# Causal attention: the mask of the odd heads added by VectorE in PSUM, with ScalarE's order and the routing rearranged

## What was changed

In the scores of stage 0, TensorE writes the mask under half 0 alone; half 1's products start their regions themselves, and VectorE adds the mask to that bank in place before its row maximum. ScalarE takes `exp` of half 1 after both copies of turned probabilities, where it stood between them. The turn of the former group's normalised rows (`tail_pe`, `tail_act`) goes behind `times_v`, and TensorE's wait for its copy goes one step later. Between stages, SP waits for the last store only in the last stage; `add_bias` and stage 2's `scale` get a wait for it. The early logits come at other places, in stage 4 in four portions. `choose` picks both experts from the shifted logits instead of the probabilities, so that the exponential runs beside it.

```diff
--- before.py
+++ after.py
@@ -148,7 +148,13 @@
 
 def all_stored(c, sp):
 
-    sp.wait_ge(c.y_stored, (c.n0 + NG) * 16 + 16)
+    if c.last:
+        sp.wait_ge(c.y_stored, (c.n0 + NG) * 16 + 16)
+
+
+def stored_before(c, engine):
+
+    engine.wait_ge(c.y_stored, (c.n0 + 1) * 16)
 
 
 def load_late(c, sp):
@@ -271,22 +278,21 @@
                 if s % 2 == 0:
                     pe.wait_ge(proj_copied, g * (G * CH) + (s // 2 * CH + 4 + 2))
                 pe.wait_ge(scores_shifted, g * (2 * S) + (2 * s + 3))
-                for half in range(2):
-                    mask = pe.matmul(score_bank[half][:, :], c.ident16[:, :], c.causal16[:, :], start=True, stop=False)
+                mask = pe.matmul(score_bank[0][:, :], c.ident16[:, :], c.causal16[:, :], start=True, stop=False)
                 if s == 2 * (G - 1):
                     mask.then_inc(c.xTs_used, 1)
                 for m in range(4):
                     for half in range(2):
                         rows, hp = slice(64 * half, 64 * half + 64), 4 * (s % 2) + m
                         last = pe.matmul(score_bank[half][:, m * P:(m + 1) * P], qT[rows, r, hp, :], kT[rows, r, hp, :],
-                                         start=False, stop=(m == 3))
+                                         start=(half == 1), stop=(half == 1 or m == 3))
                 last.then_inc(scores_done, 1)
 
             def transpose_probs(g, s, half, former):
                 q = 2 * s + half
                 pe.wait_ge(normed, g * (2 * S) + (q + 1))
                 pe.wait_ge(probsT_copied, g * (2 * S) + (q + 1))
-                if s == TAIL - 1 and half == 1 and former and not c.last:
+                if s == TAIL and half == 1 and former and not c.last:
                     pe.wait_ge(c.yT_copied, g + n0 + 1)
                 for m in range(4):
                     last = pe.transpose(probsT_bank[half][:, m * P:(m + 1) * P], probs[:, q % 4, m, :],
@@ -335,14 +341,14 @@
                     if before:
                         transpose_probs(g, s - 1, 0, former)
                     project_next(0, 3)
-                    if s == TAIL and former:
-                        pe.wait_ge(probsT_copied, g * (2 * S) + 2 * (s - 1) + 2 if before else g * (2 * S) + 2)
-                        tail_pe(c, pe, g - 1 + n0, probsT_bank[1])
                     if before:
                         transpose_probs(g, s - 1, 1, former)
                     project_next(1, 4)
                     if before:
                         times_v(g, s - 1)
+                    if s == TAIL and former:
+                        pe.wait_ge(probsT_copied, g * (2 * S) + 2 * (s - 1) + 4 if before else g * (2 * S) + 2)
+                        tail_pe(c, pe, g - 1 + n0, probsT_bank[1])
                     project_next(5)
 
             def first():
@@ -406,14 +412,14 @@
                     copy_next(2)
                     if before:
                         copy_probsT(g, s - 1, 0)
+                    copy_next(0, 3)
+                    if before:
+                        copy_probsT(g, s - 1, 1)
                     if now:
                         exp(g, s, 1)
-                    copy_next(0, 3)
+                    copy_next(1, 4, 5)
                     if s == TAIL and former:
                         tail_act(c, act, g - 1 + n0, probsT_bank[1])
-                    if before:
-                        copy_probsT(g, s - 1, 1)
-                    copy_next(1, 4, 5)
 
             def first():
                 for ch in range(CH):
@@ -429,6 +435,9 @@
                 dve.wait_ge(scores_done, g * S + (s + 1 + 3))
                 dve.wait_ge(transposed, g * (2 * S) + (q + 1))
                 src = score_bank[half][:, :].rearrange("p (m t) -> p m t", m=4)
+                if half == 1:
+                    dve.tensor_tensor(src, src, c.w["causal"][:, :].unsqueeze(1).broadcast_to([P, 4, P]), ALU.add)
+                    dve.drain()
                 dve.tensor_reduce(row_max[:, half, :], src, X, ALU.max)
                 dve.drain()
                 dve.tensor_tensor(probs[:, q % 4, :, :], src,
@@ -485,6 +494,8 @@
     FRONT = ["k", "q", "v"] if tempered else ["k", "v"]
     SIDE = [["k"], ["mlp0", "q"], ["mlp1", "mlp2", "mlp3"], ["v"]] if tempered else [[], ["k"], ["v"], []]
     BIASED, RESIDUAL, NORM, TAIL = ((2, 3), (3, 2), (3, 3), (3, 3)) if tempered else ((1, 2), (2, 0), (2, 1), (2, 3))
+    ROUTED = {(LAST, 1): range(0, c.early)} if tempered else \
+        {(LAST - 1, 1): range(0, 8), (LAST - 1, 2): range(8, 16), (LAST - 1, 3): range(16, 24), (LAST, 1): range(24, c.early)}
     sem, bank = c.sem, c.bank
     memory = ExitStack()
     sb = stage_memory(nc, memory)
@@ -680,6 +691,7 @@
 
             def add_bias(n):
                 rows = rows_of(c, n - n0)
+                stored_before(c, pool)
                 pool.tensor_tensor(rows, rows, w["bo"][:, :].unsqueeze(1).broadcast_to([P, G, P]),
                                    ALU.add).then_inc(xs_biased, 1)
 
@@ -814,11 +826,11 @@
                 for i, name in enumerate(FRONT):
                     project(0, name, i, i % 2)
 
-            def early_logits():
+            def early_logits(some):
 
                 pe.wait_ge(shift_done, B + 1)
-                pe.wait_ge(c.yT_copied, n0 + NG)
-                for b in range(c.early):
+                pe.wait_ge(c.yT_copied, n0 + some[-1] // G + 2)
+                for b in some:
                     pe.matmul(c.bank(0)[:, b * E:(b + 1) * E], c.xT_all[:, b * P:(b + 1) * P], c.router[:, :],
                               start=True, stop=True)
 
@@ -852,9 +864,9 @@
                         pe.wait_ge(outT_copied, at.at(j, TURN + 1) + 2 if values else B + 1)
                         if not values:
                             pe.wait_ge(c.yT_copied, n + 1)
-                        if at.k == LAST:
-                            early_logits()
                         tail_pe(c, pe, n, pv_bank)
+                    if (at.k, j) in ROUTED:
+                        early_logits(ROUTED[at.k, j])
 
             pe.wait_ge(zeros_set, 1)
             if not tempered:
@@ -1110,37 +1122,38 @@
         def spread(values):
             return values[:, :].unsqueeze(2).broadcast_to(wide)
 
-        def pick(values, out):
-
-            dve.tensor_reduce(best[:, :], values[:, :, :], X, ALU.max)
-            dve.drain()
-            dve.tensor_tensor(key[:, :, :], values[:, :, :], spread(best), ALU.is_equal)
-            dve.drain()
-            dve.tensor_tensor(key[:, :, :], key[:, :, :], order, ALU.mult)
-            dve.drain()
+        def first_of_equal(out):
+
             dve.tensor_reduce(best[:, :], key[:, :, :], X, ALU.max)
             dve.drain()
             dve.tensor_tensor(out[:, :, :], key[:, :, :], spread(best), ALU.is_equal)
             dve.drain()
 
+        shifted, w = self.shifted, self.w
         dve.wait_ge(self.logits_done, 1)
         dve.tensor_reduce(best[:, :], logits, X, ALU.max)
         dve.drain()
-        dve.tensor_tensor(self.shifted[:, :, :], logits, spread(best), ALU.subtract).then_inc(self.shift_done, 1)
+        dve.tensor_tensor(shifted[:, :, :], logits, spread(best), ALU.subtract).then_inc(self.shift_done, 1)
+        dve.drain()
+        dve.scalar_tensor_tensor(key[:, :, :], shifted[:, :, :], 0.0, order, ALU.is_equal, ALU.mult)
+        dve.drain()
+        first_of_equal(chosen)
+        dve.scalar_tensor_tensor(left[:, :, :], chosen[:, :, :], -3e38, shifted[:, :, :], ALU.mult, ALU.add)
+        dve.drain()
+        dve.tensor_reduce(best[:, :], left[:, :, :], X, ALU.max)
+        dve.drain()
+        dve.tensor_tensor(key[:, :, :], left[:, :, :], spread(best), ALU.is_equal)
+        dve.drain()
+        dve.tensor_tensor(key[:, :, :], key[:, :, :], order, ALU.mult)
         dve.wait_ge(self.exp_done, 1)
         dve.tensor_reduce(self.total[:, :], probs[:, :, :], X, ALU.add)
         dve.drain()
         dve.reciprocal(self.inverse[:, :], self.total[:, :])
+        first_of_equal(w)
+        dve.tensor_tensor(probs[:, :, :], probs[:, :, :], spread(self.inverse), ALU.mult)
+        dve.tensor_tensor(chosen[:, :, :], chosen[:, :, :], w[:, :, :], ALU.add)
         dve.drain()
-        dve.tensor_tensor(probs[:, :, :], probs[:, :, :], spread(self.inverse), ALU.mult)
-        dve.drain()
-        pick(probs, chosen)
-        dve.scalar_tensor_tensor(left[:, :, :], chosen[:, :, :], -2.0, probs[:, :, :], ALU.mult, ALU.add)
-        dve.drain()
-        pick(left, self.w)
-        dve.tensor_tensor(chosen[:, :, :], chosen[:, :, :], self.w[:, :, :], ALU.add)
-        dve.drain()
-        dve.tensor_tensor(self.w[:, :, :], probs[:, :, :], chosen[:, :, :], ALU.mult)
+        dve.tensor_tensor(w[:, :, :], probs[:, :, :], chosen[:, :, :], ALU.mult)
         dve.drain()
 
 
@@ -1230,6 +1243,8 @@
                 b, p = seq(g, j), g % 2
                 if j == 0 and g >= 2:
                     act.wait_ge(c.y_normed, g - 2 + n0 + 1)
```

(2 more changed lines are left out.)

## The computation

```python
# stage 0: 16 heads of 64
scores = einsum('bhsq,bhtq->bhst', q, k)
masked = where(triu(ones, k=1), -inf, scores)
weights = softmax(masked / sqrt(64), axis=-1)
out = einsum('bhst,bhtv->bhsv', weights, v)
x = layernorm(x + out.transpose(0, 2, 1, 3).reshape(b, s, -1) @ w_o.T)
# stages 2 and 5: routing over 8 experts
logits = x @ router_w.T
probs = softmax(logits, axis=-1)
topk_vals, topk_idx = top_k(probs, 2)
```

## The kernel as it stood

| what | before |
|---|---|
| median of 3 runs | 2060.69 us (2059.07 to 2062.99) |
| the profiled execution, its span | 2059.0 us, 2057.2 us |
| busy share of the span: TensorE, VectorE, ScalarE, GpSimd | 83%, 71%, 56%, 49% |
| 240 to 360 us (stage 0), of 120 us: TensorE, VectorE, ScalarE, GpSimd busy | 110.93, 67.92, 65.04, 32.56 |
| granted TensorE clock, 0 to 520 us | 1.00 |
| store of a group, from issue to landing | 2.3 us |

### Profiler output for the unedited kernel

The page is one execution under the profiler, slowest core; times in us unless marked ns, Lnnn a source line. Parts: engine busy times, 40 slices in busy tenths (PEclk is TensorE's granted clock), DMA queues, the critical chain, the costliest instruction groups (busy, mean ns, idle before and its releaser), DMA issues. The chain is left out here.

```text
span 2057.2 us, 32930 instructions
## 1 busy us (share of the span) xinstructions
PE 1701.2 (83%) x10810; PEld 1042.2 (51%) x10810; DVE 1460.2 (71%) x2147; ACT 1147.0 (56%) x1973; POOL 1003.7 (49%) x846
## 2 busy tenths in 40 slices
PE   6999999999657777776478898888975899889997
PEld 5777777777425555642223333333422566744443
DVE  3555665565499888344349999999995899666665
ACT  3555555555358887735465665566651567534444
POOL 1222222222237666714437777777675567424333
PEclk9999999999858786779789999999988899889999
DMA  4000000000000000000022101221021010000000
GB/s 143 11 12 15 10 15 10 10 15 11 12 7 4 18 8 11 6 11 21 21 83 82 68 29 79 87 87 67 26 87 46 12 39 27 17 1 11 5 10 15
DMA packets 30950, 64.32 MB, mean 31 GB/s; under 512 B 5319, under 2 KB 18068, under 8 KB 26644
## 3 DMA queue, kind: packets, MB, share of 16 engines
q1 hardware_dynamic: 30868, 63.26, 8.4%
HBM read 48.30 MB, written 2.36 MB: 25 GB/s over the span
## 5 line engine op out<-in xcount | busy, mean ns | idle before, releaser
L1769 POOL TENSOR_TENSOR m_state<-m_state,m_c_wide 128x512 f32<-128x512 f32 x256 | 335.1, 1333 | 133.9 <-DVE m_state L2036 133.9
L235 POOL TENSOR_TENSOR probs<-probs,row_inv 128x512 f32<-128x512 f32 x128 | 130.4, 1039 | 387.2 <-DVE row_inv L443 387.2
L2036 DVE TENSOR_TENSOR_SCAN m_state<-m_decay,psum 128x1024 f32<-128x1024 f32 x128 | 292.6, 2286 | 10.8
L1851 PE MATMUL psum<-m_state,w_ident 128*128 128x512 f32 x512 | 258.5, 627 | 9.6 <-POOL m_state L1769 9.1
L432 DVE TENSOR_REDUCE row_max<-psum 128x4 f32<-128x512 f32 x128 | 87.8, 686 | 201.8 <-PE psum L281 201.7
L1964 ACT ACTIVATE m_decay<-m_delta,m_minus_a 128x508 f32<-128x508 f32 x256 | 166.8, 709 | 112.8 <-DVE m_state L2036 76.2
L669 POOL TENSOR_TENSOR s_probs<-s_probs,s_row_inv 128x1232 f32<-128x1232 f32 x64 | 143.8, 2247 | 111.0 <-DVE s_row_inv L1025 110.9
L787 PE MATMUL psum<-w_ident,s_probs 128*77 128x128 f32 x1024 | 172.7, 313 | 25.6 <-POOL s_probs L669 14.4
L920 ACT ACTIVATE s_probsT<-psum 77x512 f32<-77x512 f32 x256 | 143.4, 588 | 58.0 <-PE psum L787 57.0
L787 PEld LDWEIGHTS psum<-w_ident,s_probs 128*77 128x77 f32 x1024 | 131.7, 168 | 77.8 <-issue 32.2
L376 ACT ACTIVATE probs<-probs 128x512 f32<-128x512 f32 x128 | 80.7, 631 | 155.4 <-DVE probs L434 155.4
(11 more groups left out here) (269 smaller groups left out, 3925.3 us busy)
## 6 DMA issues: line engine op xcount, KB each, us to landing
m_c_wide<-m_c_scratch SPq DMA_DIRECT2D x32, 1024.0 KB, 6.2
x_all<-ys SPq DMA_DIRECT2D x40, 256.0 KB, 2.3
ctxTs<-in_ctxT SPq DMA_DIRECT2D x16, 154.0 KB, 2.2
xTs<-in_xT SPq DMA_DIRECT2D x8, 256.0 KB, 2.7
xs<-in_x SPq DMA_DIRECT2D x8, 256.0 KB, 2.8
s_xT<-xT_all SPq DMA_DIRECT2D x8, 256.0 KB, 2.5
out<-ys SPq DMA_DIRECT2D x8, 256.0 KB, 2.3
w_f_w<-in_f_w SPq DMA_DIRECT2D x3, 512.0 KB
```

Source lines behind the costliest of these rows:

```text
L235: pool.tensor_tensor(probs[:, q % 4, :, :], probs[:, q % 4, :, :], row_inv[:, q % 4, :].unsqueeze(2).broadcast_to([P, 4, P]), ALU.mult).th ...
L1769: pool.tensor_tensor(state[:, k % R, i, :], state[:, k % R, i, :], c_wide[:, k // 2 * 2 + i, :], ALU.mult)\
L1851: last = pe.matmul(sum_bank[k % 2][:, :], c.w["ident"][:, :], state[:, k % R, i, :], start=False, stop=(k // 2 == NS // 2 - 1 and i == 1))
L2036: dve.tensor_tensor_scan(state[:, k % R, :, :].rearrange("p i c -> p (i c)"), decay[:, k % RD, :, :].rearrange("p i c -> p (i c)"), drive_ ...
```

## Expected

It took TensorE to pace stage 0, with VectorE's added pass fitting into its slack. The terms 17 + 16 + 12 + 13 - 5 = 53 us, off 2060.7, gave about 2008 us, range 1990 to 2032.

## Measured

Change in run time: -2.8%.

| what | before | after |
|---|---|---|
| median of 4 runs | 2059.88 us (2055.13 to 2062.99) | 2000.57 us (1998.85 to 2004.32) |
| ratio, with its 95% interval | | 0.9716 (0.9692 to 0.9741) |
| the profiled execution, its span | 2059.0 us, 2057.2 us | 1998.85 us, 1997.0 us |
| busy share: TensorE, VectorE, ScalarE, GpSimd | 83%, 71%, 56%, 49% | 84%, 75%, 57%, 50% |
| last residual of stage 0 (VectorE, L67) starts at | 540.71 us | 497.37 us |

The kernel became 59 us faster. In the two traces the spans differ by 60.2 us. When stage 0's last residual starts, 43.3 of them are there; the other 16.9 come later.

The account below looks back on a forecast made before the run.

Parts of the forecast that it names:

- TensorE paces the step, VectorE has 3.0 us of slack: Stage 0: TensorE busy 92% from 240 to 360 us; VectorE work is free while it fits into 3.0 us a step.
- The prediction's strongest way to the slower side: Stage 0: loop from scores closes on TensorE; added pass costs 48 us, waits stay, near 2085 us; slower has chance 0.04.
- One mask product less, 17 us: Stage 0 scores: one of two mask products per step goes, 0.27 us each, 17 us in 64 steps.
- Most of the wait before the product with v, 16 us, less 5 us for the added pass: Stage 0: 16 of 21 us waiting for turned probabilities goes; 5 us back for two LayerNorm steps per group.
- The wait for the former group's columns, 12 us: Stage 0: TensorE's 1.9 us a group wait for that copy, placed a step later, gives 12 us in seven groups.
- Outside stage 0, 13 us: Five stage ends without a 2.3 us store wait, shorter expert choices, logits off stage ends: 13 us together, without rows.

## Afterwards

### Why the prediction was right

The main cause of the 59 us is that TensorE, which paces stage 0, lost work and waits there: in three groups 17.45 us, of which 5.2 are mask products, 6.3 the wait for turned probabilities before the product with v and 5.6 the wait for the former group's columns. With stage 0 of the changed kernel and everything else as before, the time was 0.9781 of before, 45 us less. Most of that comes from the new order on ScalarE and the moved turn, and little from the mask: with both masks on TensorE again and all else of the change kept, the kernel took 2009.7 us and was still 49 us faster than before. No run has the new order on ScalarE alone. An estimate from the waits is 28 us: the 8.3 us in three groups that were gone in that run, which is 22 in eight, and the 0.9 us of the wait for columns in each of seven groups.

Point by point, each term of the sum by what it measured:

- **TensorE paces the step, VectorE has 3.0 us of slack: right, but only with the new order on ScalarE.** With the pass doubled, 15.1 us more of VectorE's time in three groups lengthened them by 3.1 us. With the exponential of half 1 put back ahead of the copies, the same single pass made the kernel 75 us slower, at 2075.3 us, and with the mask moved and nothing else the kernel before became 48 us slower, at 2104.0 us. The slack of an engine says nothing of the chain that runs through it: the row shift of half 1, its exponential and the copy behind it in ScalarE's order. The prediction's strongest way to the slower side, at 2085 us, had unreal slack too, and for the mask alone the slowdown comes. But it put the place elsewhere, at a loop through GpSimd that closes on the turning of the probabilities. In none of the eight traces does TensorE wait for GpSimd's result there between 60 and 480 us; it waits behind the turning, for its copy, before the product with v. Its 2085 us is no exact sum either: with 48 us for the pass and 17 off for the mask it is 2092, and 2079 with the 13 us outside stage 0.
- **One mask product less, 17 us: 14 us.** The two products overlap, and in three groups 5.2 us went, 0.22 us a step where 0.27 had been taken from one pair.
- **Most of the wait before the product with v, 16 us, less 5 us for the added pass: right in sum.** With both masks on TensorE and the rest of the change kept, this wait was gone in three groups (8.3 us, 22 us in all); VectorE's pass brings 2.0 us of it back, 5 us in all, in two steps of each group, next to the LayerNorm's work on VectorE. That is the 5 us that the prediction had put for these two steps. The net is 17 us where 11 had been put. What moving the mask to VectorE adds to the rest of the change is thus small: 4.4 us by the start of stage 0's last residual, 7 by the cut, 9 by the times, which include a difference in stage 1 that the mask does not touch.
- **The wait for the former group's columns, 12 us: it went, all of it.** But it was not the move's alone. With the turn back at its old place the wait was 1.0 us a group and not 1.9, and the kernel 8 us slower; the other half was the exponential ahead of that copy. With the row shift 0.78 us later and the old order kept, the same wait was 2.66 us instead of 1.88, which shows the same chain.
- **Outside stage 0, 13 us: right in size, wrong in how.** The term had no rows behind it. The stage ends were counted for the store's 2.3 us each. The one end read gives 0.6 us, since the copy of the last columns runs beside the store and ends 1.84 us after its issue; five such ends would give 3. The choice of experts gives 2.0 us in each of two stages, and the logits that no longer stand in front of the last turn of stage 4 give 6.0 less about 2.5. Together that is some 10 us.

The terms as measured add up to 14 + 17 + 13 + 10 = 54 us, against 53 in the sum. That they meet so closely is in part luck: the mask and the parts outside stage 0 were put 3 us too high each, and the net of the wait 6 us too low. The time itself fell 59 us, 6 more than the sum. In the two traces stage 0 gives 43.3 us where the sum had 40, and the rest 16.9 where it had 13. Of that rest 4.8 us lie in stage 1 (here from its first row maximum to the first maximum of stage 2), whose instructions the change leaves as they were but for the place of the logits at its end: the profiled execution of after took 331.4 us for it, that of before 336.2. Four other kernels with the changed stage 1 took 336.0 to 338.3, so this is not the change. Whether the unprofiled runs of after had it as well stays open.

The added pass took 0.69 us in the traces. The Trainium skill, VectorE: DVE Perf Modes, says under "Why PSUM operands drop a tier" that an fp32 operation with a PSUM operand runs at the engine's single rate. The trace agrees as far as it goes: the pass in place in PSUM, the row shift out of PSUM and the maximum all take 0.69 us for 512 columns, and a maximum over 1232 columns in PSUM takes 1.44 us in stage 1, so a further column costs 1.04 ns whatever the fixed part. It does not show PSUM as the slower place, for the sums over fp32 in SBUF took 0.68 and 1.43 us for the same widths.

### What to carry to other kernels

Before work is moved onto an engine with slack, follow what it delays: if a third engine, in order, holds the busiest engine's next input behind the delayed result, the move costs most of its length there, whatever the slack (here the waits grew by 0.64 us a step for a row shift that came 0.78 us later). Move that engine's late work behind the copy first, and the same move is nearly free. The two edits are worth trying apart as well as together: here the pass alone made the kernel 48 us slower, while the reordering and the moved turn, without the pass, gave most of the gain. A wait at the end of a stage is worth only the time by which it outlasts the other work that ends there, not its own length.

### What the runs showed of the hardware

TensorE's granted clock fell where its waits grew only a little. In the kernel before it waited up to 0.9 us a step for turned probabilities and 1.9 us a group for the former group's columns, and the granted clock stayed at 1.00, which is 2.4 GHz. With the mask moved and nothing else the waits were up to 1.7 and 2.7 us, and in two groups of three the products behind the longer one ran at the lower level, 1.2 GHz. Timeline and windows of that kernel:

```profile
267.37 0.63 PE L291 MATMUL psum<-w_ident,probs 128*128 128x128 f32 x4 [2.65 <-ACT xT_all L132]
...
269.31 1.98 PE L304 MATMUL psum<-probsT,v 128*64 128x128 f32 x16
```

```profile
261.66:266.66 5.00, 3.06 (x28) 2.70 (x26) 4.37 (x8) 2.17 (x6) 0.14 (x1) 1.00 0.00 0
266.66:271.66 5.00, 4.29 (x29) 3.42 (x29) 0.53 (x2) 2.09 (x5) 1.90 (x2) 0.66 0.00 0
271.66:276.66 5.00, 5.00 (x50) 4.80 (x50) 3.41 (x6) 1.87 (x4) 0.00 (x0) 1.00 0.00 0
```

The sixteen products with v took 1.98 us there and 1.09 elsewhere, and the granted clock was 0.66 for that stretch and 1.00 on both sides. It did not happen in every group: of the three in the cut, the middle one had the same wait, 2.66 us, kept 1.00 and took 68.8 us; its neighbours had 0.96 and took 71.1 and 71.2, each with a second slow stretch about its start (0.66 over 250 to 255 us and over 391 to 396), behind waits of at most 1.7 us. With the change complete but the exponential ahead of the copies, TensorE waited up to 1.7 us in every step, and the clock stayed at 1.00 in the three groups of its cut but was 0.79 over 92 to 100 us and 0.83 over 176 to 186. Behind the first 60 us of stage 0 a lower clock came only in these two kernels, whose waits were the longest; that the waits bring it, and what decides whether a given one does, stays open. The Trainium skill, TensorE: Matmul & The Clock Gate, describes under "HAM oscillation — how this bites in real kernels" a loop in which every wait puts the array back to the lower clock. This trace agrees in that the clock falls behind a wait, but the same wait did so in one group and not in the next.

Stage 1, with the same instructions but for the place of the logits, took from 331.4 to 338.5 us in eight traces at a mean granted clock of 0.73 or 0.74. Kernels that differ only in stage 0 are therefore better compared within stage 0, by a cut or by where it ends, than by their spans.
